# Token rows scattered into expert regions zeroed in advance, slots fetched as contiguous rows, and the inverse root of the heads' variances split between ScalarE and GpSimd

## The diff under test

Rows are no longer gathered by a sorted list. Each expert has a region of 2048 rows in HBM (`sorted_rows`, 8 x 2048 rows of 257 numbers, 16.8 MB); a row holds z, x and the token's number. ScalarE issues eight transfers that write zeros over all regions during the first group of self-attention. After each group of 4 tiles is routed, three small matmuls and three VectorE operations give each token's row in its expert's region, and GpSimd scatters tiles to these rows by indirect transfers, 16 in all, issued after its last addition of the pairs. VectorE then works out each slot's first row; SyncE reads it into a register and fetches 128 contiguous rows. The store's addresses are taken from the fetched rows themselves, with the rows past the expert's count sent to an address out of bounds. z is written straight into `srow`, so the two copies of it by ScalarE go. Apart from that, GpSimd's power for `h_scale` in pairs 0 to 5 becomes logarithm and exponential on ScalarE and one Newton step of four small operations on GpSimd. The loops over slots and two over pairs are unrolled.

```diff
@@ -147,7 +146,7 @@
     ctx_rows = ctx_in.rearrange("b s d -> (b s) d").rearrange("(t p) d -> p t d", p=P)
     ctx_seq = ctx_in.rearrange("b s d -> s b d")
     out_rows = out.rearrange("b s d -> (b s) d")
-    normed_rows = nc.dram_tensor("normed_rows", (TOK, ROW), F32, kind="Internal").ap()
+    sorted_rows = nc.dram_tensor("sorted_rows", (E * REGION, ROW), F32, kind="Internal").ap()
 
     ctx = ExitStack()
     with ctx:
...
@@ -393,10 +397,13 @@
                 sp.dma_start(ctx_tok[:], ctx_rows[:, bass.ds(g * G, G)]).then_inc(ctx_in_s, 16)
 
 
-            with sp.Fori(0, PAIRS) as p:
-                sp.wait_ge(rows_copied, p + 1)
-                sp.dma_start(normed_rows.rearrange("(t p) c -> p t c", p=P)[:, bass.ds(2 * p, 2)],
-                             srow[:, bass.ds(2 * p, 2)]).then_inc(rows_out, 16)
+            sp.wait_ge(slot_at_ready, 1)
+            sp.wait_ge(rows_out, 16 * TILES)
+            for i in range(SLOTS):
+                s = i % ROWS_HELD
+                at = sp.value_load(slot_at[0:1, i:i + 1], min_val=0, max_val=E * REGION - P)
+                reach(sp, y_ready, i - ROWS_HELD + 1)
+                sp.dma_start(frow[:, s], sorted_rows[bass.ds(at, P), :]).then_inc(frow_in[s], 16)
             for s in range(RING):
                 sp.wait_ge(out_done[s], 16 * len(range(s, SLOTS, RING)))
 
...
@@ -495,13 +502,39 @@
                 rows = bass.ds(2 * p, 2)
                 nc.gpsimd.tensor_tensor(srow[:, rows, D:2 * D], xall[:, rows, :], h_out[:, pp], ALU.add).then_inc(x2_ready, 1)
 
+            def scatter(g):
+
+                pool.wait_ge(numbers_set, 1)
+                pool.wait_ge(zeros_out, 16 * E)
+                pool.wait_ge(dest_ready, g + 1)
+                if g < GROUPS - 1:
+                    pool.wait_ge(x2_ready, 2 * g + 2)
+                else:
+                    pool.wait_ge(x2_late, 1)
+                    pool.wait_ge(x2_ready, PAIRS - 1)
+                for t in range(g * G, g * G + G):
+                    pool.indirect_dma_start(sorted_rows, bass.IndirectOffsetOnAxis(ap=dest[:, t:t + 1], axis=0),
+                                            srow[:, t], None, bounds_check=E * REGION - 1,
+                                            oob_is_err=False).then_inc(rows_out, 16)
+
+            def newton(p, pp):
+
+                r, t = h_guess[:, pp], h_term[:, pp]
+                pool.wait_ge(h_guess_ready, p + 1)
+                nc.gpsimd.tensor_tensor(t, r, r, ALU.mult).then_inc(newton_step, 1)
+                pool.wait_ge(newton_step, 3 * p + 1)
+                nc.gpsimd.tensor_tensor(t, t, h_var[:, pp], ALU.mult).then_inc(newton_step, 1)
+                pool.wait_ge(newton_step, 3 * p + 2)
+                nc.gpsimd.tensor_scalar(t, t, -0.5, 1.5, ALU.mult, ALU.add).then_inc(newton_step, 1)
+                pool.wait_ge(newton_step, 3 * p + 3)
+                nc.gpsimd.tensor_tensor(h_scale[:, pp], t, r, ALU.mult).then_inc(h_scale_ready, 1)
+
             def pair(p, pp, last=False):
 
+                if there(p - 2):
+                    newton(p - 2, pp)
                 if there(p - 2):
                     add_heads(p - 2, pp, p - 1, p - 1)
-                if there(p - 1) and not last:
-                    pool.wait_ge(h_var_ready, p)
-                    root(h_scale[:, 1 - pp], h_var[:, 1 - pp], PH).then_inc(h_scale_ready, 1)
                 if there(p - 2):
                     pool.wait_ge(z_var_ready, p - 1)
                     root(z_rstd[:, pp], z_var[:, pp], 2).then_inc(z_rstd_ready, 1)
...
@@ -562,50 +596,24 @@
             for p in range(4):
                 pair(p, p % 2)
             decay_rows(g + 1)
-            with pool.Fori(2, GROUPS - 1) as g:
-                for pp in range(2):
-                    pair(2 * g + pp, pp)
-            pair(PAIRS - 2, 0)
+            for p in range(4, PAIRS - 1):
+                pair(p, p % 2)
...
 
             pair(PAIRS - 1, 1, last=True)
-
             add_heads(PAIRS - 1, 1, PAIRS, PAIRS - 1)
-
-
-            def gather(i, s):
-
-                pool.wait_ge(tile_token_set, i + 1)
-                apart(pool, pool_tick)
-                pool.indirect_dma_start(frow[:, s], None, normed_rows, bass.IndirectOffsetOnAxis(ap=tile_token[:, s:s + 1], axis=0),
-                                        bounds_check=TOK - 1, oob_is_err=False).then_inc(frow_in[s], 16)
+            for g in range(GROUPS):
+                scatter(g)
 
 
             def store(i, s):
                 pool.wait_ge(y_ready, i + 1)
-                apart(pool, pool_tick)
                 pool.indirect_dma_start(out_rows, bass.IndirectOffsetOnAxis(ap=tile_token[:, s:s + 1], axis=0),
                                         f_out[:, s, :], None, bounds_check=TOK - 1,
                                         oob_is_err=False).then_inc(out_done[s], 16)
 
 
-            nc.gpsimd.memset(frow[:], 0.0).then_inc(zeros_set, 1)
-            pool.wait_ge(zeros_set, 4)
-            pool.wait_ge(in_tile_ready, 1)
-            nc.gpsimd.tensor_tensor(number_in_tile[:, 1], in_tile[:], const("number_low").unsqueeze(2).to_broadcast([P, TILES, SLOTS]),
-                                    ALU.mult).then_inc(low_ready, 1)
-            for t in range(TILES - POOL_ROWS, TILES):
-                nc.gpsimd.tensor_scalar(in_row[:, t], nth_row[:], pos_row[:, t:t + 1], None, ALU.is_equal).then_inc(last_rows_ready, 1)
-            pool.wait_ge(rows_out, 16 * PAIRS)
-            for i in range(AHEAD):
-                gather(i, i)
-            with pool.Fori(0, ROUNDS) as k:
-                for s in range(RING):
-                    store(k * RING + s, s)
-                    gather(k * RING + s + AHEAD, (s + AHEAD) % RING)
-            for i in range(ROUNDS * RING, SLOTS):
+            for i in range(SLOTS):
                 store(i, i % RING)
-                if i + AHEAD < SLOTS:
-                    gather(i + AHEAD, (i + AHEAD) % RING)
...
@@ -659,10 +667,14 @@
 
             def late_setup(i):
 
+                if i == 9:
+                    act.wait_ge(zero_row_set, 1)
+                    for e in range(E):
+                        act.dma_start(sorted_rows[e * REGION:(e + 1) * REGION].rearrange("(p k) c -> p k c", p=P),
+                                      zeros[:].unsqueeze(1).to_broadcast([P, REGION // P, ROW])).then_inc(zeros_out, 16)
                 if i == 2:
...
@@ -761,14 +773,19 @@
                 nc.scalar.activation(x_abs[:, pp], src[:, :, XD], ACT.Abs).then_inc(x_abs_ready, 1)
                 nc.scalar.activation(h_sq[:, pp], src[:, :, 0:XD], ACT.Square).then_inc(h_sq_ready, 1)
 
+            def head_scale(p, pp):
+
+                act.wait_ge(h_var_ready, p + 1)
+                reach(act, h_scale_ready, p - 1)
+                nc.scalar.activation(h_log[:, pp], h_var[:, pp], ACT.Ln).then_inc(h_log_ready, 1)
+                act.wait_ge(h_log_ready, p + 1)
+                nc.scalar.activation(h_guess[:, pp], h_log[:, pp], ACT.Exp, scale=-0.5).then_inc(h_guess_ready, 1)
+
             def normed(p, pp):
 
-                act.wait_ge(zn_ready, 2 * p + 2)
                 apart(act, act_tick)
-
                 act.wait_ge(zn_turned, p + 1)
                 copy(zn_t[:, pp], zt_b[:, 256 * pp:256 * pp + 256]).then_inc(zn_t_ready, 1)
-                copy(srow[:, bass.ds(2 * p, 2), 0:D], zn[:, pp]).then_inc(rows_copied, 1)
 
             def pair(g, pp, gates_of=None):
                 p = 2 * g + pp
...
@@ -820,7 +839,6 @@
             act.preload_act_table(ACT.Gelu)
             act.wait_ge(zn_turned, PAIRS)
             copy(zn_t[:].rearrange("p a c -> p (a c)"), zt_b[:]).then_inc(zn_t_ready, 2)
-            copy(srow[:, 2 * p:2 * p + G, 0:D].rearrange("p (a t) d -> p a t d", a=2), zn[:]).then_inc(rows_copied, 2)
 
...
@@ -857,12 +875,7 @@
             act.wait_ge(expert_in, 32)
             for i in range(HELD - 1):
                 first_weights(i, i, expert(i))
-            for i in range(RING):
-                hidden(i, i % HELD)
-            with act.Fori(1, ROUNDS) as k:
-                for s in range(RING):
-                    hidden(k * RING + s, s % HELD)
-            for i in range(ROUNDS * RING, SLOTS):
+            for i in range(SLOTS):
                 hidden(i, i % HELD)
 
 
...
@@ -918,6 +931,9 @@
 
             def late_setup(i):
 
+                if i == 2:
+                    V.tensor_copy(srow[:, :, 2 * D:ROW].bitcast(I32), const("number").unsqueeze(2)).then_inc(numbers_set, 1)
+                    V.tensor_scalar(carried[:, 0].rearrange("p e t -> p (e t)"), const("reset"), 0.0, None, ALU.mult).then_inc(carried_ready, 1)
                 if i == 3:
...
@@ -1156,7 +1172,8 @@
             def z_normalise(p, pp):
                 dve.wait_ge(z_rstd_ready, p + 1)
                 for k in range(2):
-                    V.tensor_scalar(zn[:, pp, k], x2(p, k), z_mv[:, pp, k, 0:1], z_rstd[:, pp, k:k + 1], ALU.subtract,
```

(238 more changed lines are left out.)

83 lines of the change are left out of this document (44 added, 39 removed).

## The computation

```python
x = x + attn(layernorm(x), ...)                        # 32 sequences of 64 tokens, D = 128, 16 heads, rope, softmax
x = x + xattn(layernorm(x), ctx_1024, ctx_1024, ...)   # gated, 8 heads of 16
#   end of xattn:
#   var = jnp.var(h, axis=-1, keepdims=True)           # one for each token and head
#   h_norm = (h - mean) / jnp.sqrt(var + 1e-5)
z = layernorm(x)
x = x + ffn(z, ...)

def ffn(x, gate_W, gate_b, W1, b1, W2, b2):            # 8 experts, DFF = 512, 2048 tokens
    logits = jnp.einsum('btd,de->bte', x, gate_W) + gate_b
    top1 = jnp.argmax(logits, axis=-1).reshape(-1)
    for e in range(8):
        mask = (top1 == e)[:, None]
        h = gelu(flat_x * mask @ W1[e] + b1[e])
        out = out + (h @ W2[e] + b2[e]) * mask
```

## The kernel as it stood

| what | before |
|---|---|
| median time of 3 runs (lowest, highest) | 277.44 us (276.75, 277.69) |
| the profiled execution, its own time | 275.1 us |
| span of its profile | 273.3 us |
| TensorE busy | 218.5 us (80%) |
| VectorE busy | 180.4 us (66%) |
| GpSimd busy | 157.0 us (57%) |
| ScalarE busy | 134.4 us (49%) |
| end of the routing, 193 to 206 us: TensorE, VectorE, GpSimd busy | 3.19, 8.89, 5.48 us |
| expert stage, 220 to 245 us: TensorE, ScalarE, GpSimd busy | 23.01, 17.56, 19.20 us |
| granted TensorE clock, 193 to 206 us, share of full speed | 0.50 |
| DMA engines' mean busy share, 40 to 60 us and 100 to 130 us | 0.05, 0.03 |

### One profiled run, no edit

How to read it: one execution, slowest core, us unless ns; L and a number is a source line. 1 busy time by engine, 2 the same in 40 slices (tenths; PEclk the granted TensorE clock), 3 DMA queues, 4 the chain that set the end, 5 groups by cost and what they waited for, 6 DMA issues and landing times.

```text
span 273.3 us, 6335 instructions
## 1 busy us (share of the span) xinstructions
PE 218.5 (80%) x1961; PEld 178.9 (65%) x1962; DVE 180.4 (66%) x512; ACT 134.4 (49%) x308; POOL 157.0 (57%) x152
## 2 busy tenths in 40 slices
PE   0867987899999999979998997816136999889870
PEld 0435766678877988767886785705026898788760
DVE  2679999997999899877567989885771222222210
ACT  1203745943554257755575753513005876766630
POOL 3149949029705952483147886850066577777742
PEclk9999999999999999999999999965556999999996
DMA  6699600000010001000000111111203121111000
GB/s 222 168 195 357 183 1 2 14 28 4 1 35 3 0 0 41 2 0 0 2 0 5 38 41 38 41 40 38 77 0 99 47 71 53 58 57 53 21 16 0
DMA packets 16829, 14.02 MB, mean 51 GB/s; under 512 B 7005, under 2 KB 13844, under 8 KB 16804
## 3 DMA queue, kind: packets, MB, share of 16 engines
q1 hardware_dynamic: 14964, 10.55, 13.5%
q0 software_dynamic: 1840, 3.16, 4.0%
HBM read 11.46 MB, written 3.60 MB: 55 GB/s over the span
## 4 chain that ended last, share of the span: by engine, by line
PE 39%; DVE 24%; issue 13%; DMA 11%; POOL 7%; ACT 3%; SPq 1%; POOLq 1%; DVEq 0%; ACTq 0%
PE bank L1358 33%; DMA out<-v_blk,tile_token 7%; PE bank L1418 3%; DVE smax L972 3%; DMA xall<-in_x 2%; DMA k_slot<-normed_rows,tile_token 2%; DVE prob L976 2%; DVE xn L1159 2%; POOL h_scale L416 1%; DVE d_lhs L1192 1%; POOL out L586 1%; ACT d_rhs L613 1%; POOL rot L422 1%; PE bank L1453 1%; POOL k_slot L579 1%
## 5 line engine op out<-in xcount | busy, mean ns | idle before, releaser
L622 ACT ACTIVATE prob<-prob 128x512 f32<-128x512 f32 x32 | 20.2, 630 | 36.4 <-DVE prob L976 36.1
L1358 PE MATMUL bank<-k_slot,q_part 128*128 128x256 f32 x128 | 34.6, 394 | 4.0 <-DVE k_slot L1098 2.7
L832 ACT ACTIVATE prob<-bank,b_t 128x128 f32<-128x128 f32 x92 | 26.3, 368 | 11.4 <-PE bank L1358 11.3
L586 POOL DMA_INDIRECT out<-v_blk,tile_token x23 | 23.2, 1011 | 12.5 <-DVE tile_token L1317 5.3
L579 POOL DMA_INDIRECT k_slot<-normed_rows,tile_token x23 | 23.8, 1035 | 8.6 <-issue 6.4
L1327 DVE TENSOR_TENSOR v_blk<-bank,k_slot 128x128 f32<-128x128 f32 x23 | 6.7, 291 | 30.0 <-PE bank L1358 30.0
L1358 PEld LDWEIGHTS bank<-k_slot,q_part 128*128 128x128 f32 x128 | 21.8, 189 | 7.0 <-issue 4.9
L1358 PEld LDWEIGHTS bank<-v_blk,prob_t 128*64 128x64 f32 x512 | 21.7, 137 | 6.3 <-issue 4.4
L1358 PE MATMUL bank<-w_sb,prob 128*128 x184 | 24.5, 276 | 0.6 <-ACT prob L832 0.5
L1358 PE MATMUL bank<-v_blk,prob_t 128*64 128x18 f32 x512 | 23.3, 213 | 1.0 <-ACT prob_t L613 1.0
L972 DVE TENSOR_REDUCE smax<-bank 128x8 f32<-128x512 f32 x32 | 21.9, 683 | 2.6 <-PE bank L1358 2.5
(11 more groups left out here) (192 smaller groups left out, 509.0 us busy)
## 6 DMA issues: line engine op xcount, KB each, us to landing
w_sb<-in_L_ffn_W SPq DMA_DIRECT2D x1, 2048.0 KB, 9.7
normed_rows<-srow SPq DMA_DIRECT2D x8, 256.0 KB, 2.2
ctx_tok<-in_ctx SPq DMA_DIRECT2D x4, 256.0 KB, 2.7
ctx_v<-in_ctx SPq DMA_DIRECT2D x2, 512.0 KB, 6.4
xall<-in_x SPq DMA_DIRECT2D x1, 768.0 KB, 6.4
cst<-constants SPq DMA_DIRECT2D x1, 692.5 KB, 4.4
k_slot<-normed_rows,tile_token POOLq DMA_INDIRECT x23, 2.8
out<-v_blk,tile_token POOLq DMA_INDIRECT x23, 2.3
```

The source lines that it names most:

```text
L586: pool.indirect_dma_start(out_rows, bass.IndirectOffsetOnAxis(ap=tile_token[:, s:s + 1], axis=0), f_out[:, s, :], None, bounds_check=TOK - ...
L622: nc.scalar.activation(prob[:, i % 4], prob[:, i % 4], ACT.Exp, scale=HD ** -0.5).then_inc(exped, 1)
L832: o = nc.scalar.activation(f_hid[:, s, f], bank[s % 2][:, f], ACT.Gelu, bias=b1_t[:, bass.ds(e * FC + c, 1)])
L1358: mm = lambda o, a, b, start=True, stop=True: T.matmul(o, a, b, start=start, stop=stop, skip_group_check=True)
```

## Expected

The prediction took the end to hang on the first slot's rows and the slots' pace, set by GpSimd's gather and store. Terms -5.9 + 3 - 1.5 = -4.4 us took 277.44 to 273.0 us, range 266.5 to 281.0.

## Timing with the edit

Run time went up by 24.0%.

The changed kernel took 344.52 us (median of 4 runs, 339.21 to 346.65) against 277.31 us before (4 runs, 276.75 to 277.69). The ratio is 1.2395, 95% interval 1.2256 to 1.2534: it is slower by 67.2 us. The ratios here and in the experiments are taken over the fast runs alone, because some executions of any of these kernels are one to three per cent slower than the rest, so they differ a little from the quotient of the medians printed beside them. The prediction was 273.0 us, in a range of 266.5 to 281.0.

The account below looks back on a forecast made before the run.

Parts of the forecast that it names:

- the zeroing, 16.8 MB written during attention, where DMA is nearly idle, should be off the path: Zeroing writes during attention: expected off the path because DMA is nearly idle there, with no time in the sum.
- its way to end slower: Eight 2.1 MB zeroing transfers hold ScalarE at issue, or scatters take longer; 8 us lost at either gives about 281 us.
- The pace of the slots: Slots: GpSimd left only the store, so TensorE's 2.20 us a slot should hold; 19 x 0.31 gives 5.9 us back.
- The start of the slots: After GpSimd's last addition: 16 scatters take 21 us, landing and fetch 2.5 us each; first transpose at 209, 3 us lost.
- The pairs: Pairs: GpSimd loses six powers of 2,906 ns, mostly hidden, VectorE gets about ten rank operations; 1.5 us gained net.

## Afterwards

### Why the prediction was wrong

The main cause: ScalarE is held for 63.8 us at the issue of the eight zeroing transfers, in the middle of self-attention, and TensorE, VectorE and GpSimd wait behind it. Issued by SyncE, which nobody waits for, the same kernel with the same 16.8 MB took 276.69 us in place of 344.52; the transfers alone, added to ScalarE in the kernel before, took it from 277.42 to 334.94 us.

**The step that failed** is "the zeroing, 16.8 MB written during attention, where DMA is nearly idle, should be off the path". It looked at the DMA engines and found them free, which was right: with SyncE issuing, the same bytes, written beside the end of self-attention and the pairs, left the time at that of before. It did not price the issuer. The prediction had the hold at the issue only as its way to end slower, and gave it 8 us; it was eight times that. The trace before had a hint, in SyncE's timeline and in what DMA moved in each of the page's 40 slices:

```profile
10.64 2.93 SPq L379 DMA_DIRECT2D ctx_v<-in_ctx  x2
13.60 2.17 SPq L380 DMA_DIRECT2D rw<-in_L_ffn_gate_W  x1
...
GB/s 222 168 195 357 183 1 2 14 28 4 1 35 3 0 0 41 2 0 0 2 0 5 38 41 38 41 40 38 77 0 99 47 71 53 58 57 53 21 16 0
```

Two loads of 512 KB in pieces of 256 bytes took SyncE 2.93 us to issue together, and the 4 KB load after them 2.17 us, where most single issues took about 0.4. The bytes gave a scale: 16.84 MB at the 168 to 357 GB/s that DMA moved in the first five slices of that trace are 47 to 100 us of writing (an estimate), and an issuer is spared only the part that can be outstanding. Here that was about two transfers: the second issue took 2.24 us, the third 9.67 and the fourth 9.83, which is one transfer's time at 212 GB/s. What can be outstanding is counted in pieces: still issued by ScalarE, but with 16 rows written as one piece of 16,448 bytes, which makes 1,152 packets in place of 16,512 for the same bytes, the hold was 8.38 us and the kernel took 289.07. The bytes went at some 410 GB/s then, which alone would have left about 30 us.

The Trainium skill's page "Perfetto Trace Analysis", section "DMA Instruction — HWDGE (DVE, Sync)", says that the profiled window of such an instruction ends once its descriptors are generated and the sequencer is free, and that a DMA engine may begin before that when more descriptors are generated than fit in the descriptor buffer. The trace agrees as far as it goes: windows of 9.7 to 10.6 us on ScalarE while the DMA engines write, after a first one of 0.66 us; that it is this buffer which is full is a reading, and no run here shows it. The Trainium skill's page "DMA: Bandwidth & Descriptors", section "Issuing engines are not separate DMA queues", calls the time to initiate a DMA "usually small relative to the DMA itself"; for the first two transfers here it was, for the eight together it was 63.8 us on ScalarE, and the measurement decides.

**The clock after the stall**: the prediction had no term for it. TensorE was busy for 0.48 us of the 61 from 55 to 116 us, and its granted clock fell to 0.5, the lower level (1.2 GHz); from 116 to 123 us it still was 0.50. In the profiled execution VectorE's first decay keys, the start of the pairs, came 66.8 us later: 1.6 us were lost before the stall began, 63.2 us are the wait, and 2.0 us came after it. From ScalarE's first instruction after the wait to the decay keys it took 73.3 us, and 71.3 before, from the same instruction at 51.44 us to 122.7. TensorE's next four products account for 1.8 of these 2.0 us, 3.78 us in place of 1.98; the rows of before and then that of after:

```profile
50.78 0.63 ACT L622 ACTIVATE prob<-prob 128x512 f32<-128x512 f32 x1 [0.21 <-DVE prob L976]
51.44 1.28 ACT L613 ACTIVATE d_rhs<-cst 32x512 f32<-32x512 f32 x2
...
54.37 1.98 PE L1358 MATMUL bank<-xn_t,w_t 128*128 128x512 f32 x4 [0.51 <-ACT xn_t L613]
```

```profile
119.16 3.78 PE L1381 MATMUL bank<-xn_t,w_t 128*128 128x512 f32 x4 [63.68 <-ACT xn_t L621]
```

The short wait of 8.5 us, with long pieces, cost the same in clock: 2.2 us. A later dip, 0.73 from 189.5 to 199.5 us while TensorE was busy for 9.74 of the 10, lies in the pairs; their stretch was 65.6 us long here, and 62.6 us with the zeroing on SyncE, where the first 10 us of the pairs ran at 1.00. The kernel with long pieces has the same dip and 65.4 us. The kernel before with the writes alone added had the long wait, no dip, and 60.3 us, so the wait by itself does not bring the dip; what does stays open.

**The pace of the slots**: forecast to go from a mean of 2.51 us to TensorE's 2.20, 5.9 us back from slot 3 on. That held: slot 0 to slot 22 took 48.1 us in place of 54.7, 6.6 us back; from slot 3 on it was 47.7 against 41.4, 6.3 us back at 2.18 us a slot. With the gathers gone from GpSimd, it is idle ahead of every store, 39.2 us in 23 waits for VectorE's result.

**The start of the slots**: forecast 26 us from GpSimd's last addition to the first transpose (23.2 before), because 16 scatters at 1.31 us each queue behind it. Measured 27.6 us, and 27.4 with the zeroing on SyncE: the scatters took 21.8 and 21.2 us, as forecast, and landing and fetch 5.4 and 5.1 us. The term was right in kind and 1.4 us short.

**The pairs**: forecast 1.5 us gained, from six powers taken off GpSimd less the added VectorE operations of the ranks. With the zeroing on SyncE the pairs took 62.6 us against 60.4 before, a loss of 2.2 us: the term had the wrong sign. Up to the last decay keys the stretch is 46.1 us before, 46.1 with the new routing and the writes but without the split root, and 47.5 with the split as well, so there the writes and the new routing are free on balance and the split itself costs 1.4 us. It takes 11.3 us of busy time off an engine that did not limit the pairs. Behind the last decay keys the loss is 0.8 us, which was not tied to a part. In the whole time the split does not show: 276.69 us with it, 277.27 without, within the scatter of the runs.

Without the stall these terms cancel. With the zeroing on SyncE the milestones against before stand at +0.6 us at the first decay keys, +2.8 at the last addition, +7.0 at the first transpose, +7.0 at slot 0, +0.3 at slot 22 and -0.3 at the end. The faster slots pay for the later start, and the sum forecast at -4.4 us is a time that cannot be told from before.

### What to carry to other kernels

A transfer costs its issuer little only while few pieces are outstanding. Before a large transfer goes to an engine that computes, work out its writing time from the bytes and a rate of the trace, count its pieces, and give it to an engine that nobody waits for (276.69 us here), or, second best, make the pieces long (289.07 us, where short pieces took 344.52).

When an engine is relieved of one of two jobs in a steady stage, look for where the other job's work is now queued in one block: here the faster slots were worth 6.6 us, and the 16 scatters ahead of them took 4.4 of that back.

### What the runs showed of the hardware that was not expected

ScalarE's and SyncE's queues behave alike: eight transfers of 2,048 pieces of 1,028 bytes took 63.8 us to issue on ScalarE in the changed kernel, 59.9 us on ScalarE in the kernel before, and 59.9 us on SyncE. On ScalarE the first two issues took 2.95 us together. In 16 KB pieces the same bytes needed 8.4 us to issue, and they were written at 409 to 448 GB/s, about twice the 212 of the short pieces.

DMA engines at over nine tenths busy for some 70 us, moving over 210 GB/s, most of it writes from SBUF to HBM, left the work beside them as it was: with the writes under way from 106 us on, first decay keys came at 123.3 us against 122.7 before, and with the split root undone as well, the pairs took 46.1 us up to their last decay keys, as before.
